# Cross-attention of a Perceiver block: work reordered across five engines, part of it moved between VectorE and GpSimd

**Profile.** How to read it: one execution, slowest core, us unless ns; L and a number is a source line. 1 busy time by engine, 2 the same in 40 slices (tenths; PEclk the granted TensorE clock), 3 DMA queues, 4 the chain that set the end, 5 groups by cost and what they waited for, 6 DMA issues and landing times. The chain is left out here.

```text
span 1634.6 us, 27801 instructions
## 1 busy us (share of the span) xinstructions
PE 1428.3 (87%) x10912; PEld 1066.5 (65%) x10912; DVE 1153.8 (71%) x1305; ACT 731.3 (45%) x986; POOL 1059.5 (65%) x550
## 2 busy tenths in 40 slices
PE   4999999999999999999989999997697777827995
PEld 4767776776776676677667667764444444517995
DVE  2697587568659757856965885787676999644663
ACT  3454445544435543444554444443345333224773
POOL 4386569757547974854986674676134999443885
PEclk8999999999999999999999999999798999958998
DMA  5000021000003000000300000000214700092333
GB/s 177 14 10 11 1 88 50 1 14 16 7 14 100 24 2 14 20 1 27 100 11 1 24 11 1 1 2 4 82 37 190 199 1 0 8 371 56 61 60 58
DMA packets 62382, 76.37 MB, mean 47 GB/s; under 512 B 6385, under 2 KB 47985, under 8 KB 61857
## 3 DMA queue, kind: packets, MB, share of 16 engines
q1 hardware_dynamic: 57168, 68.51, 13.4%
q0 software_dynamic: 5088, 6.11, 2.5%
HBM read 58.39 MB, written 17.25 MB: 46 GB/s over the span
## 5 line engine op out<-in xcount | busy, mean ns | idle before, releaser
L413 POOL TENSOR_TENSOR xa_prob_sum<-xa_prob_sum,xa_probs 128x1024 f32<-128x1024 f32 x234 | 564.4, 2412 | 198.4 <-ACT xa_probs L516 183.0
L613 DVE TENSOR_REDUCE xa_maxes<-psum 128x2 f32<-128x1024 f32 (+1 forms) x288 | 333.3, 1161 | 231.3 <-PE psum L842 229.8
L516 ACT ACTIVATE xa_probs<-xa_probs 128x1024 f32<-128x1024 f32 x272 | 287.8, 1059 | 421.0 <-DVE xa_probs L638 420.7
L638 DVE TENSOR_TENSOR xa_probs<-psum,xa_max_rows 128x1024 f32<-128x1024 f32 x272 | 329.8, 1215 | 2.8 <-POOL xa_prob_sum L413 1.0
L885 PE MATMUL psum<-xa_probs,xa_vals 128*64 128x256 f32 x2176 | 270.1, 387 | 1.3 <-ACT xa_probs L516 1.2
L885 PEld LDWEIGHTS psum<-xa_probs,xa_vals 128*64 128x64 f32 x2176 | 142.0, 136 | 98.0 <-issue 34.1
L767 PE MATMUL psum<-xa_wv_hi,xa_ctx_hi 128*128 128x256 f32 x512 | 149.6, 292 | 28.4 <-DVE xa_maxes L613 28.4
L869 PE MATMUL psum<-xa_q_hi,xa_k_hi 64*128 64x256 f32 x1088 | 157.2, 284 | 1.0 <-DVE xa_probs L638 0.9
L871 PE MATMUL psum<-xa_q_lo,xa_k_hi 64*128 64x256 f32 x1088 | 154.4, 279 | 0.0
L873 PE MATMUL psum<-xa_q_hi,xa_k_lo 64*128 64x256 f32 x1088 | 154.3, 279 | 0.0
L842 PE MATMUL psum<-xa_k_hi,xa_q_hi 64*128 64x512 f32 (+1 forms) x604 | 136.6, 455 | 12.5 <-DVE xa_maxes L613 8.5
(11 more groups left out here) (337 smaller groups left out, 2939.5 us busy)
## 6 DMA issues: line engine op xcount, KB each, us to landing
xa_ctx_in<-in_ctxT_dram SPq DMA_DIRECT2D x32, 512.0 KB, 3.7
ex_slots<-mx_blank_tile SPq DMA_DIRECT2D x2, 4372.5 KB, 36.4
xa_stage<-in_L_xattn_Wk_dram SPq DMA_DIRECT2D x32, 128.0 KB, 2.5
xa_stage<-in_L_xattn_Wv_dram SPq DMA_DIRECT2D x16, 256.0 KB, 3.0
ex_raw<-in_L_ffn_w_gate_dram SPq DMA_DIRECT2D x8, 512.0 KB, 10.5
ex_raw<-in_L_ffn_w_up_dram SPq DMA_DIRECT2D x8, 512.0 KB, 10.8
ex_raw<-in_L_ffn_w_down_dram SPq DMA_DIRECT2D x8, 512.0 KB, 11.1
ex_xt<-ex_slots SPq DMA_DIRECT2D x15, 265.0 KB, 2.7
```

The lines of the kernel that those rows point to most:

```text
L413: pool.tensor_tensor(prob_sum[:, :], prob_sum[:, :], probs[:, n % RING, :], ALU.add).then_inc(summed, 1)
L516: nc.scalar.activation(probs[:, n % RING, :], probs[:, n % RING, :], ACT.Exp, scale=HD ** -0.5).then_inc(exp_done, 1)
L613: dve.tensor_reduce(maxes[:, qt, :, g:g + 1], max_banks(v, g, qt)[:, :, 0:group_keys(g)[1]], AX_X, ALU.max).then_inc(max_reduced, 1)
L638: dve.tensor_tensor(probs[:, n % RING, :].rearrange("p (h t q) -> p h t q", h=2, t=2), S[:, 2 * (n % 2):2 * (n % 2) + 2, :].rearrange("p h ...
```

**Old kernel.**

| | before |
|---|---|
| time, median of 3 runs | 1638.0 us (1632.49 to 1638.19) |
| profiled execution, its own time | 1636.36 us |
| its span in the trace | 1634.6 us |
| TensorE matmul, busy | 1428.3 us (87%) |
| VectorE, busy | 1153.8 us (71%) |
| GpSimd, busy | 1059.5 us (65%) |
| ScalarE, busy | 731.3 us (45%) |

**Computes.**

```python
# x: (4, 256, 256) latents, ctx_1024: (4, 4096, 256)
x = x + xattn(layernorm(x), ctx_1024, Wq1, Wk1, Wv1, Wk2, Wv2, Wo, bo)
...
def xattn(x1, x2, ...):            # 8 heads of 64
    q = heads(x1 @ Wq1)
    k = concat(heads(x1 @ Wk1), heads(x2 @ Wk2))     # 256 + 4096 keys
    v = concat(heads(x1 @ Wv1), heads(x2 @ Wv2))
    attn = softmax(q @ k.T * 64 ** -0.5)
    return (attn @ v).reshape(...) @ Wo + bo
```

**Modification.**

- GpSimd's sum: the two halves of `prob_sum` are folded before the last tile's exponentials are ready, and the last tile is added as two halves into the folded one. GpSimd's work on the weights and two context chunks moves behind that.
- VectorE's `split_keys` (the keys' low part) moves behind the second `shift` of a step in odd units; the first steps of even units keep it where it was.
- `normalize` moves from VectorE to GpSimd for all units but the last.
- The last tile's values of a pair are projected in an even unit's step 1, not step 0.
- Start: the first values' weights are split on VectorE, not GpSimd; the first chunk's keys are projected ahead of the own values; the context chunks are loaded before the other latents; the other latents' layernorm (`norm_rest`) moves from group 1 to group 4, its last part from groups 2 to 4 to groups 5 to 7.

```diff
...
             if u % 2 == 0 and u > 0:
-                return [(u // 2, HG - 1)] if d == 0 else []
+                return [(u // 2, HG - 1)] if d == 1 else []
             return []
...
             load_chunk(0, 1)
+            for c in range(2, CHUNKS):
+                load_chunk(0, c)
             sp.dma_start(X1[:, QT:TT, :], x[1:B, :, :].rearrange("b (t p) d -> p (b t) d", p=P)).then_inc(rest_loaded, 16)
             sp.dma_start(bo_sb, bo.rearrange("(a d) -> a d", a=1).broadcast_to([P, D])).then_inc(rest_loaded, 16)
-            for c in range(2, CHUNKS):
-                load_chunk(0, c)
             sp.dma_start(wo_sb[:, :, :], wo.rearrange("(c p) n -> p c n", p=P)).then_inc(rest_loaded, 16)
...
 
+            def normalize(u):
+                b, p = u // PAIRS, u % PAIRS
+                pool.wait_ge(sums_inverted, u + 1)
+                if u == 0:
+                    pool.wait_ge(bias_added, TT)
+                if b > 0 and p == 0:
+                    pool.wait_ge(out_projected, b)
+                pool.tensor_tensor(heads_T[:, p, :], raw[:, 0, :], raw[:, 1, :], ALU.mult).then_inc(o_normalized, 1)
             def fold_sums(u):
 
+                n = (u + 1) * HG - 1
                 both = prob_sum[:, :].rearrange("p (h t q) -> p h t q", h=2, t=2)
-                pool.wait_ge(summed, sums_done((u + 1) * HG - 1))
+                new = probs[:, n % RING, :].rearrange("p (h t q) -> p h t q", h=2, t=2)
+                pool.wait_ge(summed, sums_done(n) - 1)
                 pool.tensor_tensor(both[:, :, 0, :], both[:, :, 0, :], both[:, :, 1, :], ALU.add).then_inc(folded, 1)
+                pool.wait_ge(exp_done, n + 1)
+                pool.wait_ge(folded, 2 * u + 1)
+                pool.tensor_tensor(both[:, :, 0, :], both[:, :, 0, :], new[:, :, 0, :], ALU.add).then_inc(folded, 1)
+                pool.wait_ge(folded, 2 * u + 2)
+                pool.tensor_tensor(both[:, :, 0, :], both[:, :, 0, :], new[:, :, 1, :], ALU.add).then_inc(summed, 1)
 
...
             split_weights(0)
-            split_values_weights(0)
             for c in range(CHUNKS):
...
                     add_probs(u, 2 * d - 1)
+                if d == STEPS - 1 and u < U - 1:
+                    fold_sums(u)
+                elif d >= 1 and not (u == U - 1 and late(2 * d)):
+                    add_probs(u, 2 * d)
                 if d == STEPS - 1 and u + 2 < U:
                     split_weights(u + 2)
-                if d >= 1 and not (u == U - 1 and late(2 * d)):
-                    add_probs(u, 2 * d)
-                if d == STEPS - 1 and u < U - 1:
-                    fold_sums(u)
+                if u > 0 and d == (1 if u % 2 == 0 or u == U - 1 else 2):
+                    normalize(u - 1)
                 if d == 3 and u % 2 == 0 and u + 2 < U:
                     split_values_weights(u // 2 + 1)
-                c = chunk_due(u, d)
-                if c is not None:
-                    split_chunk(u // PAIRS + 1, c)
+                for e in {STEPS - 2: (), STEPS - 1: (d - 1, d)}.get(d, (d,)):
+                    if chunk_due(u, e) is not None:
+                        split_chunk(u // PAIRS + 1, chunk_due(u, e))
                 if d == 6 and u + 2 < U:
...
             for g in range(NG):
-                store_k_hi(0, g)
-                if g + AHEAD < CHUNKS:
+                if g != 1:
+                    store_k_hi(0, g)
+                if g > 0 and g + AHEAD < CHUNKS:
                     split_chunk(0, g + AHEAD)
...
                     store_values(0, j)
-                if g == 1:
+                if g == 0:
+                    store_k_hi(0, 1)
+                    split_chunk(0, AHEAD)
+                if g == 4:
                     norm_rest.root(act, 0)
...
                         store_k_hi(v, d + 1)
+                    for c, j in v_due(u, d):
+                        store_values(c, j)
                     exponentials(u, 2 * d + 1)
...
 
+            def split_values_weights():
+                dve.wait_ge(wv_hi_done, 1)
+                dve.tensor_tensor(wv_lo[:, :, :, :].rearrange("p k c n -> p (k c n)"), wv_raw,
+                                  wv_hi[:, :, :, :].rearrange("p k c n -> p (k c n)").bitcast(F32),
+                                  ALU.subtract).then_inc(wv_split, 1)
             def split_q(v):
...
 
-            def normalize(u):
-                b, p = u // PAIRS, u % PAIRS
-                dve.wait_ge(sums_inverted, u + 1)
-                if u == 0:
-                    dve.wait_ge(bias_added, TT)
-                if b > 0 and p == 0:
-                    dve.wait_ge(out_projected, b)
-                dve.tensor_tensor(heads_T[:, p, :], O[:, 0:N1] if u == U - 1 else raw[:, 0, :], raw[:, 1, :],
+            def normalize_last():
+                dve.wait_ge(sums_inverted, U)
+                dve.wait_ge(o_normalized, U - 1)
+                dve.tensor_tensor(heads_T[:, PAIRS - 1, :], O[:, 0:N1], raw[:, 1, :],
                                   ALU.mult).then_inc(o_normalized, 1)
...
             split_own(0)
+            split_values_weights()
             split_q(0)
...
                 split_keys(0, g)
-                if g == 1:
+                if g == 4:
                     dve.wait_ge(rest_loaded, 48)
...
                         reduce_max(0, g - 1, qt)
-                if 2 <= g < 5:
-                    for t in (2 * g - 4, 2 * g - 3):
+                if 5 <= g < 8:
+                    for t in (2 * g - 10, 2 * g - 9):
                         norm_rest.apply(dve, 0, X1[:, QT:TT, :], xl_next, t)
...
                         invert_sums(u - 1)
-                        normalize(u - 1)
                     continue
...
                     reduce_max(v, d - 1, 1)
-                    if u % 2 == 1 or d == 1:
+                    if u % 2 == 0 and d == 1:
                         split_keys(v, d)
                 shift(u, 2 * d)
+                if following and u % 2 == 1 and d == STEPS - 1:
+                    split_keys(v, d)
                 if following:
...
                         invert_sums(u - 1)
-                    if u % 2 == 1 and d == (2 if following else 1):
-                        normalize(u - 1)
-                    if following and u % 2 == 0:
-                        split_keys(v, d + 1)
+                    if following:
+                        split_keys(v, d + 1 if u % 2 == 0 else d)
                 elif following:
...
             invert_sums(U - 1)
-            normalize(U - 1)
+            normalize_last()
             add_output(B - 1)
...
                     if part is prob_sum:
-                        pe.wait_ge(summed if u == U - 1 else folded, sums_done(U * HG - 1) if u == U - 1 else u + 1)
+                        pe.wait_ge(summed, sums_done((u + 1) * HG - 1))
                     last = 1 if u == U - 1 else 0
...
             project_queries(0)
+            project_keys(0, 0, 0, 0)
             for g in range(NG - 1):
-                project_keys(0, g, 0, 0)
+                if g != 1:
+                    project_keys(0, max(1, g), 0, 0)
                 for j in group_tiles(g):
...
                         project_keys(v, d + 1, maxima, values)
+                        for c, j in v_due(u, d):
+                            project_values(c, j, maxima)
+                            values += 1
                     for j in weighed:
                         weigh(u, j)
-                    for c, j in v_due(u, d):
-                        project_values(c, j, maxima)
-                        values += 1
                     if u % 2 == 1:
+                        for c, j in v_due(u, d):
+                            project_values(c, j, maxima)
+                            values += 1
                         project_keys(v, d + 1, maxima, values)
...
```

**Predicted.** TensorE was taken to bound the cross-attention, with time to win only in its waits. Savings of 27, 11 and 13 us make 51, less 7 given back: 1638.0 - 44 = 1594 us, range 1580 to 1612.

**Outcome.** The kernel now needs 2.8% less time.

| | before | after |
|---|---|---|
| time, median of 4 runs | 1636.6 us (1632.49 to 1638.19) | 1589.8 us (1588.66 to 1592.28) |
| ratio, after to before | | 0.972, 95% interval 0.9696 to 0.9743 |
| span of the profiled execution | 1634.6 us | 1587.1 us |
| the first unit's maxima are ready (first copy into `max_rows`) | 78.0 us | 63.2 us |
| the last unit's maxima are ready (16th copy) | 1094.9 us | 1049.7 us |

The span is 47.5 us shorter. The copies into `max_rows` cut it in three: the start gave 78.0 - 63.2 = 14.8 us, the fifteen units between the first and the last copy gave (1094.9 - 78.0) - (1049.7 - 63.2) = 30.4 us, and the rest 2.3 us, which says little, as that last part alone lies between 535.9 and 542.1 us in the traces of this document. TensorE's work is the same (10912 matmuls, busy 1428.3 and 1424.4 us); what went is idle time, and at the start also time at the lower clock.

The account below looks back on a forecast made before the run.

Parts of the forecast that it names:

- The odd units' wait: Values' projection in odd units waiting for a maximum, 32.2 us in 52 pieces; low part behind second shift saves 27 us.
- The start: Layernorm's 8.5 us wait and most of the 4.0 us for values' weights go, slow clock shortens: 13 us together.
- The sums: TensorE's 13.2 us wait for sums: one 1.28 us fold fewer behind the last exponentials, no weights between; 11 us saved.
- give-back of 7 us: Loss allowed: even units' step 0 loses values' 1.4 us and the fold's wait; GpSimd takes normalizations and a chunk queue.
- The normalization: GpSimd takes the normalizations, named within the 7 us given back; VectorE's shifts and reductions may set even units' step 0 pace.
- The other side: GpSimd, later with sums, holds up shifts reusing its buffers: 3.5 us in each of 16 units, 1650 us; slower given 0.03.

**Why the prediction was right.**

It forecast 1594 us, between 1580 and 1612, against 1589.8 measured. (A unit is one pair of heads of one batch, in nine steps, 0 to 8; odd units also project values.) The main cause of the gain is the place of one VectorE operation of 0.7 us in odd units: with the keys' low part moved behind the maximum alone, in the kernel before, the time fell from 1637.59 to 1611.81 us, and with it put back in the changed kernel it rose from 1589.8 to 1620.09.

- **The odd units' wait.** I read from the timeline that VectorE worked without a gap up to the maximum that TensorE waited for, and that the low part was wanted only later; I counted 27 us. By itself it brought 25.8 us, and TensorE's wait for the maxima fell from 32.2 to 1.3 us in that run. In the changed kernel it is 5.7 us, seven waits of 0.8 us, all in even units. Reasoning and size were right.
- **The start.** I counted 13 us, most of it from the layernorm that waited for data with a maximum behind it. The first unit's maxima came 14.8 us earlier. With the layernorm alone put back, the kernel took 1601.69 us, 11.9 us more, with an idle of 12.9 us on TensorE and a granted clock of 0.54 from 28 to 38 us, where the idle ends, as I had argued. How much the layernorm's move would bring alone in the kernel before is not shown.
- **The sums.** I counted 11 us. This term was too large: with the sums alone put back as before, the kernel took 1595.84 us, 6.0 us more. The wait of 13 us does go, but the context chunks now stand behind the sum on GpSimd, and TensorE waits 4.9 us for them and 2.6 us more for the keys' high part. My give-back of 7 us named the queue of chunks and the emptied step 0 as causes, without saying which part pays for them; it was about what this part costs itself. That 11 less 7 comes near 6.0, and with it the total near the measured one, is partly luck.
- **The normalization.** I took its move to GpSimd for a small load and not for a condition. That was the gap in my account: with normalization alone put back on VectorE, the kernel took 1618.95 us, 29.2 us more, since a reciprocal of 1.75 us and a normalization of 2.10 us then delay a maximum in step 0 of even units, and TensorE, idle for 3 us behind it, goes on at the lower clock. The prediction did say that VectorE might set the pace there. With the values' projection put back into step 0 as well, the time was 1591.42 us. So the two moves cancel: moving the values opens a hole, and moving the normalization closes it.
- **The other side.** I named GpSimd holding up the shifts in every unit, 3.5 us each. It did not occur: VectorE's waits ahead of its shifts for GpSimd's sums come to 0.3 us in all.

The parts, each by its own run or by the start's mark, are 25.8 for the low part, 14.8 for the start, 6.0 for the sums and 1.6, not clear of nothing, for the two moves together: 48.2 us, against 46.8 between the medians. The losses from undoing single parts add up to more (30.3 + 29.2 + 6.0 + 11.9 = 77.4 us), because undoing the normalization alone makes a loss that the kernel before never had.

**What to carry to other kernels.**

On an engine that works in program order, ask of each operation ahead of a result that another engine waits for whether anyone wants it sooner; if not, move it behind, even where it is short and the engine has much idle time, since the wait was paid some 50 times. When work is moved out of a step, look at what ran in its shadow on the other engines: that becomes the critical path and has to move too. And undo parts in pairs as well as singly, since a part can look worth 29 us when it only repairs what another part broke.

**What the runs showed of the hardware that was not expected.**

VectorE's normalization of 128x256 elements, with both inputs in SBUF, took 1.10 to 2.17 us in the kernel before (median 1.68); the one with an input in PSUM took 0.425 us, and GpSimd did the SBUF form in 0.73 us after the change (median of 15). In the timeline with normalization put back on VectorE, GpSimd's addition ran from 198.91 to 201.25 us, and the normalization, issued at 199.43, ended at 201.53, 0.28 us after it. The Trainium skill, page "SBUF — State Buffer", section "Who interferes with whom", says that a VectorE instruction with two SBUF inputs contends with a GpSimd instruction that reads SBUF; the trace agrees: with GpSimd idle at the start, VectorE's split of the first values' weights, also with two SBUF inputs and four times as many elements, took 1.22 us at 13.92 us. So do the normalizations of the kernel before: all 15 with both inputs in SBUF began while an addition of GpSimd ran, and the eleven whose addition has a row of its own ended 0.27 to 0.29 us after it. The normalization itself was never run beside an idle GpSimd.

One idle of about 3 us on TensorE in each of seven even units cost more than itself. With the normalization alone back on VectorE, the granted clock was 0.53 from 201 to 208 us, at the end of one of them and behind it, and matmuls of 256 columns began 0.21 us apart instead of 0.12; around each of the seven, the worst ten microseconds had a granted clock of 0.66 to 0.84. Of the 28.2 us that this kernel lost between the first and the last copy into `max_rows`, 10.5 us were longer waits and 18.0 us the same matmuls at work longer. A shorter idle did it once: with the sums put back as before, the granted clock fell to 0.50 behind one of fourteen waits for the sums, of 1.67 us, while in the kernel before none of its fourteen waits of up to 1.7 us lowered it.
